# Pairs of three members moved from VectorE's products to weights scaled on the fly, with narrow gates and a 376-wide tail

**Trace summary.** The page is one execution under the profiler, slowest core; times in us unless marked ns, Lnnn a source line. Parts: engine busy times, 40 slices in busy tenths (PEclk is TensorE's granted clock), DMA queues, the critical chain, the costliest instruction groups (busy, mean ns, idle before and its releaser), DMA issues.

```text
span 868.7 us, 20305 instructions
## 1 busy us (share of the span) xinstructions
PE 732.3 (84%) x7438; PEld 288.2 (33%) x7438; DVE 839.5 (97%) x298; ACT 728.6 (84%) x2544; POOL 787.9 (91%) x462
## 2 busy tenths in 40 slices
PE   4888888888888888888898888888988888888886
PEld 1333333333333333333333333333333333333332
DVE  6999999999999999999999999999999999999997
ACT  4887789788889777898888797788898777978887
POOL 7999989899999899899999998999999898989992
PEclk9999999999999999999999999999999999999999
DMA  3112211111212111111121112122112121211431
GB/s 43 35 37 38 36 32 37 38 30 38 41 28 41 38 30 36 32 37 37 33 41 36 32 38 37 30 36 40 30 37 42 30 36 34 36 36 30 120 108 50
DMA packets 14493, 34.70 MB, mean 40 GB/s; under 512 B 6140, under 2 KB 6336, under 8 KB 14480
## 3 DMA queue, kind: packets, MB, share of 16 engines
q0 software_dynamic: 9216, 25.37, 16.5%
q1 hardware_dynamic: 5264, 9.18, 3.4%
HBM read 29.99 MB, written 4.48 MB: 40 GB/s over the span
## 4 chain that ended last, share of the span: by engine, by line
DVE 49%; issue 24%; PE 14%; ACT 11%; DVEq 1%; DMA 1%; ACTq 0%; POOL 0%
DVE pairs L361 49%; PE score L433 8%; ACT pairs L506 6%; PE score L426 4%; ACT hidden L540 2%; PE members L409 2%; ACT ringed L495 1%; ACT all_gates L526 0%; DMA gathered<-in_table_dram,soon_idx 0%; DVEq L158 0%; ACT ringed L496 0%; DVEq L355 0%; DMA raw_soon<-in_r_group_dram 0%; ACT firsts_table L490 0%; DVE last_sums L372 0%
## 5 line engine op out<-in xcount | busy, mean ns | idle before, releaser
L361 DVE TENSOR_TENSOR pairs<-members,ringed 128x3312 f32<-128x3312 f32 (+2 forms) x256 | 826.9, 3304 | 17.6 <-ACT ringed L496 17.4
L433 PE MATMUL score<-pairs,weights 128*32 128x376 f32 x6144 | 553.2, 507 | 49.6 <-ACT gates L522 45.1
L270 POOL TENSOR_TENSOR pairs<-ringed 128x2208 f32<-128x2208 f32 (+1 forms) x128 | 528.1, 4126 | 23.3 <-ACT ringed L496 21.3
L506 ACT ACTIVATE pairs<-ringed 128x47 f32<-128x47 f32 (+1 forms) x2048 | 472.6, 327 | 0.0
L433 PEld LDWEIGHTS score<-pairs,weights 128*32 128x32 f32 x6144 | 189.7, 114 | 329.4 <-issue 299.1
L252 POOL DMA_INDIRECT gathered<-in_table_dram,person_idx x186 | 180.5, 971 | 38.4 <-issue 32.8
L409 PE MATMUL members<-ident,gathered 128*128 128x128 f32 (+1 forms) x512 | 128.4, 303 | 75.3 <-DVE pairs L361 72.3
L540 ACT ACTIVATE hidden<-score,bias 128x1128 f32<-128x1128 f32 x127 | 152.6, 1202 | 18.8 <-PE score L433 17.9
L409 PEld LDWEIGHTS members<-ident,gathered 128*128 128x128 f32 (+1 forms) x512 | 70.7, 138 | 197.6 <-issue 146.9
L522 ACT ACTIVATE gates<-score,bias 128x1128 f32<-128x1128 f32 x31 | 37.2, 1201 | 106.9 <-PE score L426 106.9
L274 POOL TENSOR_TENSOR pairs<-ringed 128x184 f32<-128x184 f32 x128 | 76.5, 598 | 0.0
(11 more groups left out here) (63 smaller groups left out, 23.2 us busy)
## 6 DMA issues: line engine op xcount, KB each, us to landing
gathered<-in_table_dram,person_idx POOLq DMA_INDIRECT x186, 3.5
sum_rows<-hidden SPq DMA_DIRECT2D x124, 17.6 KB
gate_rows<-gates SPq DMA_DIRECT2D x31, 70.5 KB, 2.0
all_gates<-gate_rows SPq DMA_DIRECT2D x1, 1692.0 KB, 7.7
all_sums<-sum_rows SPq DMA_DIRECT2D x1, 1692.0 KB, 13.2
all_gates<-gate_rows SPq DMA_DIRECT2D x1, 493.5 KB, 4.3
all_sums<-sum_rows SPq DMA_DIRECT2D x1, 493.5 KB, 5.3
raw_rows<-in_r_group_dram SPq DMA_DIRECT2D x1, 96.0 KB, 2.4
```

Source lines behind the costliest of these rows:

```text
L270: nc.gpsimd.tensor_tensor(rows_of(q % 2, k0, ROWS + 1 - k0), repeated(ringed[:, q, :, HEADS:G], ROWS + 1 - k0), ring_from(q, k0, ROWS + 1 ...
L361: nc.vector.tensor_tensor(rows_of(q % 2, k0, nk), repeated(here[:, :, HEADS:G], nk), ring_from(q, k0, nk), ALU.mult).then_inc(done, 1)
L433: last = nc.tensor.matmul(score[CT * t:CT * (t + 1), q % 2, s, 0:SEG], weights[:, c, :], pairs[:, q % 2, c, t, s * SEG:(s + 1) * SEG], sta ...
L506: last = nc.scalar.activation(pairs[:, q % 2, c, t, col:col + G - 1 - a], ringed[:, q, u, a + 1:G], ACT.Copy, scale=ringed[:, q, u, a:a + 1])
```

**Starting point.**

- median of 3 runs: 870.02 us (867.8 to 870.47)
- profiled execution: 870.39 us, span 868.7 us
- TensorE matmul busy: 732.3 us (84%), 7438 instructions
- VectorE busy: 839.5 us (97%), 298 instructions
- ScalarE busy: 728.6 us (84%), 2544 instructions
- GpSimd busy: 787.9 us (91%), 462 instructions
- chain that ended last: VectorE 49%, issue 24%, TensorE 14%, ScalarE 11%

**Computes.**

```python
v = person_embed[group]                       # 512 x 48 x 256
iu, ju = np.triu_indices(48, k=1)             # 1128 pairs
e = v[:, iu, :] * v[:, ju, :]
h = sigmoid(einsum('bpd,dh->bph', e, W1) + b1)        # 30 hidden
a = sigmoid(einsum('bph,ho->bpo', h, W2) + b2)[..., 0]
a_hat = softmax(a, axis=1)
second = einsum('bpd,bp,d->b', e, a_hat, p)
y = sigmoid(first + second) * 2.0 - 1.0       # first: sum of first_embed over the group
```

**Modification.** Three members of each group (XH = 3) leave the ring, which has 43 members then. Their 47 + 46 + 45 pairs are no longer multiplied: VectorE multiplies the first-layer weights by each of the three members (two instructions per quad, 384 elements a partition each), and TensorE scores the members themselves with those weights, 24 matmuls of 45 to 47 columns per quad. Two other members remain ScalarE's heads. Rows are 43 wide, 21 of them: VectorE makes 14 or 15 (13 in the last step), GpSimd the rest; there is no half row. The third segment of products is 238 columns wide. Gates are made for two quads at a time into columns that the scores leave free, 94 wide: 24 matmuls for each half step, accumulated over the segments, and a read of 2 x 94 columns; they go out in six transfers. The last step's gates lie in 96 partitions by 376 columns. Mask building moves behind GpSimd's loop.

```diff
-    RN = G - HEADS
-    ROWS = RN // 2 - 1
-    HALF = RN // 2
+    LEAD = XH + HEADS
+    RN = G - LEAD
+    ROWS = (RN - 1) // 2
+    HALF = RN // 2 if RN % 2 == 0 else 0
...
-    ROWS_DVE = (16, 17, 16, 17)
-    ROWS_DVE_LAST = (16, 16, 16, 16)
+    ROWS_DVE = (14, 14, 14, 15)
+    ROWS_DVE_LAST = (13, 13, 13, 13)
...
+                        for c in range(CH):
+                            head = here[:, c * QB:(c + 1) * QB, 0:XH]
+                            nc.vector.tensor_tensor(
+                                scaled_w[:, q % 2, c, :, :, :],
+                                bass.AP(head.tensor, head.offset, list(head.ap) + [[0, CT]]),
+                                bass.AP(weights[:, c, :].tensor, weights[:, c, :].offset,
+                                        [weights[:, c, :].ap[0], [0, QB], [0, XH], [1, CT]]), ALU.mult)
                         for k0, nk, done in ((1, ROWS_FIRST, s_first_seg),
                                              (1 + ROWS_FIRST, rows_dve(n, q) - ROWS_FIRST, s_edve)):
...
+                def make_gates(h):
+
+                    for qq in range(PQ):
+                        for s in range(SEGS):
+                            for j in range(QB):
+                                at = s * SEG + j * QUARTER
+                                nc.tensor.matmul(gates_of[CT * j:CT * (j + 1), qq, :], gate_w[:, s, :],
+                                                 hidden[:, PQ * h + qq, at:at + QUARTER],
+                                                 start=(s == 0), stop=(s == SEGS - 1))
...
+                def make_head_scores(q):
+
+                    col = X_AT - (SEGS - 1) * SEG
+                    for a in range(XH):
+                        for c in range(CH):
+                            for t in range(QB):
+                                nc.tensor.matmul(score[CT * t:CT * (t + 1), q % 2, SEGS - 1, col:col + G - 1 - a],
+                                                 scaled_w[:, q % 2, c, t, a, :], ringed[:, q, c * QB + t, a + 1:G],
+                                                 start=(c == 0), stop=(c == CH - 1))
+                        col += G - 1 - a
...
                         pe.wait_ge(s_first_seg, quads_to(n, q))
-                        scored = [make_scores(q, 0)]
+                        first = make_scores(q, 0)
+                        make_head_scores(q)
...
+                        if half_before(n, q):
+                            pe.wait_ge(s_read, quads_to(n, q - 1))
+                            make_gates(half_before(n, q)[1])
                         pe.wait_ge(s_edve, quads_to(n, q))
```

More of the change, by code:

```diff
@@ L30, in group_scores_program @@
     PAIRS = G * (G - 1) // 2
+    XH = 3
     HEADS = 2
-    RN = G - HEADS
-    ROWS = RN // 2 - 1
-    HALF = RN // 2
+    LEAD = XH + HEADS
+    RN = G - LEAD
+    ROWS = (RN - 1) // 2
+    HALF = RN // 2 if RN % 2 == 0 else 0
     HALF_AT = ROWS * RN
     HEADS_AT = HALF_AT + HALF
+    X_AT = HEADS_AT + sum(G - 1 - XH - a for a in range(HEADS))
     RING = G + ROWS
@@ L61, in group_scores_program @@
     assert D == CH * P and PAIRS == SEGS * SEG and SEG <= 512 and GT * P == OB * G and 2 * QB * G == 3 * P and 1 + HID <= CT
-    assert STEPS * STEP_B == B and TILE_ROWS == STEPS * 2 * GT and HEADS_AT + 2 * G - 3 == PAIRS
+    assert STEPS * STEP_B == B and TILE_ROWS == STEPS * 2 * GT and X_AT + sum(G - 1 - a for a in range(XH)) == PAIRS
+    assert GATE_ROWS <= GATE_STRIDE and STEP_QUADS == 2 * PQ and 2 * SEG <= X_AT and SEG + QUARTER <= 512
     assert ROWS_FIRST < min(ROWS_DVE + ROWS_DVE_LAST) and max(ROWS_DVE + ROWS_DVE_LAST) < ROWS
@@ L99, in group_scores_program @@
         ringed = sb("ringed", [P, STEP_QUADS, U, RING])
-        pairs = sb("pairs", [P, 2, CH, QB, PAIRS])
+        pairs = sb("pairs", [P, 2, CH, QB, X_AT])
+        scaled_w = sb("scaled_w", [P, 2, CH, QB, XH, CT])
         hidden = sb("hidden", [P, STEP_QUADS, PAIRS])
-        gates = sb("gates", [P, PAIRS])
+        gates = sb("gates", [P, 2, PQ, QUARTER])
         all_sums = sb("all_sums", [P, FG, PAIRS])
         all_gates = sb("all_gates", [P, FG, PAIRS])
-        last_sums = sb("last_sums", [P, PAIRS])
+        last_gates = sb("last_gates", [TAIL, SEG])
+        last_sums = sb("last_sums", [TAIL, SEG])
         stat = sb("stat", [P, 5, FG])
-        DEN, RDEN, NUM, FIRST, TOTAL = range(5)
-        last_stat = sb("last_stat", [P, 3])
-        total_last = sb("total_last", [P, FG])
+        DEN, NUM, RDEN, FIRST, TOTAL = range(5)
+        last_stat = sb("last_stat", [TAIL, 2])
+        last_rden = sb("last_rden", [P, 1])
         result = sb("result", [FG, P])
@@ L113, in group_scores_program @@
         score = psum("score", [P, 2, SEGS, 512])
+        gates_of = score[:, 0, 0:PQ, SEG:SEG + QUARTER]
+        last_gates_of = members[0:TAIL, 0, P:P + SEG]
+        last_ratio = members[:, 1, 3 * P:3 * P + 2]
         s_soon, s_rows, s_const, s_w2 = sem("s_soon"), sem("s_rows"), sem("s_const"), sem("s_w2")
@@ L176, in is_last_quad, with half_before @@
             return is_last(n) and q == STEP_QUADS - 1
-        def gate_set(n):
-            return 0 if is_last(n) else 1
+        def half_before(n, q):
+            if q == 0 and not is_first(n):
+                return n - 1, 1
+            if q == PQ and not is_last(n):
+                return n, 0
+            return None
         def beyond(n, q):
@@ L204, in fetch_early @@
                 def fetch_early(steps_done, done, pieces):
-                    sp.wait_ge(s_gateout, 16 * steps_done)
+                    for s in s_gateout:
+                        sp.wait_ge(s, 16 * PQ * SEGS * steps_done)
                     for s in s_sumout:
@@ L212, in _, with store_gates @@
                 whole = P * (FG - 1)
+                def store_gates(n, h):
+                    for qq in range(PQ):
+                        quad_rows = gate_rows[bass.ds(STEP_B * n + QB * (PQ * h + qq), QB), :]
+                        for s in range(SEGS):
+                            part = quad_rows[:, s * SEG:(s + 1) * SEG].rearrange("t (j w) -> j t w", w=QUARTER)
+                            sp.dma_start(part, gates[s:P:GATE_STRIDE, h, qq, :]).then_inc(s_gateout[h], 16)
                 def step(n):
@@ L228, in step @@
                                          hidden[0:P:CT, q, :]).then_inc(s_sumout[q], 16)
[L229 to L234, removed]
+                        if half_before(n, q):
+                            store_gates(*half_before(n, q))
+                step(0)
+                with sp.Fori(1, EARLY_STEP) as n:
                     step(n)
@@ L238, in _ @@
                              for dst, rows in ((all_gates, gate_rows), (all_sums, sum_rows))])
-                step(STEPS - 2)
+                with sp.Fori(EARLY_STEP, STEPS - 1) as n:
+                    step(n)
                 step(STEPS - 1)
@@ L284, in _ @@
                     gather_odd(o)
-                nc.gpsimd.memset(spread[:, :], 0.0)
+                for n in range(STEPS):
+                    for q in range(STEP_QUADS):
+                        multiply(n, q)
+                        o = 2 * n + (q + 1) // 2 + 1
+                        if n == 0 and q == 1:
+                            pool.wait_ge(s_idx, 1)
+                        if 2 <= o < 2 * STEPS:
+                            (gather_even if q % 2 else gather_odd)(o)
                 nc.gpsimd.memset(group_of[:, :, :], 1.0)
-                nc.gpsimd.memset(oct_of[:, :], 1.0).then_inc(s_ident0, 1)
+                nc.gpsimd.memset(oct_of[:, :], 1.0)
+                nc.gpsimd.memset(spread[:, :], 0.0).then_inc(s_ident0, 1)
                 pool.wait_ge(s_ident0, 2)
-                nc.gpsimd.affine_select(out=spread[:, :], in_=spread[:, :], compare_op=ALU.not_equal, fill=1.0,
-                                        base=GATE_STRIDE * LATE, pattern=[[-GATE_STRIDE, P]], channel_multiplier=1)
                 groups8 = group_of[:, :, :].rearrange("p j (o g) -> p j o g", g=OB)
@@ L300, in _ @@
                                         pattern=[[OB, OCTS_BLOCK]], channel_multiplier=-1).then_inc(s_masks, 1)
[L301 to L308, removed]
+                last_of = spread[:, LATE:P].rearrange("p (q t) -> p q t", t=QB)
+                for s in range(SEGS):
+                    nc.gpsimd.affine_select(out=last_of, in_=last_of, compare_op=ALU.not_equal, fill=1.0, base=-CT * s,
+                                            pattern=[[-1, STEP_QUADS], [-GATE_STRIDE, QB]],
+                                            channel_multiplier=1).then_inc(s_ident0, 1)
+                    pool.wait_ge(s_ident0, 4 + s)
             @block.vector
@@ L430, in make_scores, with make_last_gates @@
+                def make_last_gates(q, s):
+                    return nc.tensor.matmul(last_gates_of[CT * s:CT * (s + 1), :], gate_w[:, q, :],
+                                            hidden[:, q, s * SEG:(s + 1) * SEG], start=(q == 0), stop=(q == STEP_QUADS - 1))
                 def make_scores(q, s):
```

(86 more changed lines are left out.)

121 lines of the change are left out of this document (68 added, 53 removed).

**Outcome.** New time over old: 1.0135, so slower.

| | before | after |
|---|---|---|
| median | 869.34 us (4 runs, 867.8 to 870.47) | 881.05 us (4 runs, 877.42 to 883.46) |
| ratio after to before | | 1.0135, 95% interval 1.0113 to 1.0157 |
| profiled execution | 870.39 us, span 868.7 us | 877.42 us, span 875.7 us |
| VectorE busy | 839.5 us (97%) | 810.3 us (93%) |
| GpSimd busy | 787.9 us (91%) | 820.9 us (94%) |

What follows compares the result with a forecast made beforehand. VectorE and GpSimd were taken to bound the loop at about 6.45 us per quad against 6.6, saving 128 x 0.15 = 19 us, plus about 2 us in the tail: 850 us, 8 times in 10 between 830 and 900.

Steps and rivals of the forecast that it cites:

- the one way up that was described: TensorE in the loop: narrow weight loads do not overlap, 38 ns or more each, about 7.1 us per quad, 930 us; slower 0.30.
- GpSimd's price: GpSimd per quad in the loop: 2,322 elements at 2.03 ns, 4.7 us for 4.13 + 0.60, so it stays at 6.4.
- The gathers with their gaps: GpSimd's 180.5 + 38.4 us in the loop, spread over 128 quads within its 6.4 us per quad.
- VectorE: Loop: 5,670 elements at 1.05 ns, 5.95 us, plus four instructions' fixed part, 6.15 to 6.4 us per quad.
- TensorE, the doubt: TensorE in the loop: at 25 ns per narrow instruction a quad needs about 6.3 us, just under the pace.
- ScalarE: its saving: ScalarE in the loop: it loses most of a 1.2 us read per step.
- The tail: After the last score: less to read, exponentiate and sum in a narrower tail, about 2 us saved.

**Why the prediction was wrong.**

The prediction had the kernel 2% faster, at 850 us (830 to 900), with VectorE and GpSimd allowing 6.45 us a quad. It came out 1.35% slower, at 881.05 us. The direction was wrong; that the range held the time is luck, since the one way up that was described is a slow TensorE, which did not come.

**Main cause: GpSimd became the bound, at 6.66 us a quad.** In the trace of the changed kernel GpSimd works through a step in 26.65 us with no wait for any engine, TensorE waits 109.4 us for its products and VectorE 51.1 us for the scores behind them. With one row in three of four quads given back to VectorE and all else as changed, the kernel took 853.4 us, 0.985 of the kernel before: the 28 us between that and 881.05 us are what these rows cost on GpSimd. Against the 6.4 us a quad of the forecast, 6.66 us make some 33 us over 128 quads, about the whole miss of 31 us.

**The step that failed** is GpSimd's price: the forecast took its products at 4.7 us a quad, in place of 4.13 + 0.60 us, and so left it at 6.4 us with its gathers. Two sizes in it were off.

- The products measured (3 x 5.07 + 4.33) / 4 = 4.885 us a quad. Taking the old mean of 2.03 ns an element was a fair reading of the old rows: narrower rows at the old distances cost 0.33 us + 1.87 ns an element, which would make 4.67 us. The changed kernel pays 0.21 us more, 27 us over 128 quads. The reason is neither the width of 43, nor the packed or odd layout, nor VectorE's new instructions: with the scaling left out the products still took 5.06 and 4.32 us. With 43 members in the ring, 21 rows and the new shares, GpSimd's two factors lie 15 to 21 places apart in the ring, where they lay 17 to 22 places apart. In a variant of the kernel before, with rows of 43 and only the factors' places changed from quad to quad, 6 rows went from 4.17 us (17 to 22) to 4.32 (16 to 21) and 4.45 us (15 to 20). For 7 rows the change from 17 to 23 to 15 to 21 is 4.97 to 5.08 us, and the other 0.14 us above the line is not explained.
- The gathers with their gaps were taken as (180.5 + 38.4) / 128 = 1.71 us a quad. That spreads 186 gathers over 128 quads, where a step of the loop holds 6 for 4 quads, and leaves small gaps out: the step shows 7.15 us of them, 1.79 us a quad. So GpSimd's floor before was 6.46 us, as a step of 25.83 us without a wait shows, where the forecast's sum gives 6.43 and was written 6.4. At the old price of the products (4.67 us) it would have stayed at 6.46 us, an estimate.

By the trace's own count, from 868.7 to 875.7 us: GpSimd's first product starts 2.9 us earlier (11.4 for 14.2 us, the masks moved behind the loop); from it to the end of the last product takes 8.7 us more; the tail takes 1.2 us more. The 8.7 us are +23.2 us of products (627.8 for 604.6), -20.8 us of waiting in front of them (2.5 for 23.3), and the remaining 6.3 us, worked out as the rest: the row product and the half product used to overlap by some 0.05 us a quad. So GpSimd's waits all but vanished, and its longer products took more than that.

The profiled execution is 7 us slower and the medians 11.7 us. The rest lies between executions of the changed kernel (877.4 to 883.5 us). Traces of two variants of it, one without the scaling and one without the narrow matmuls after the first step, point to the start: with the masks moved, GpSimd's first products fall beside VectorE's making of the gate weights, and a small VectorE instruction that started just after such a product lasted 4.9 us, as long as the product. The profiled execution of the changed kernel escaped this by 0.02 us (its last such instruction started at 11.36 us, the product at 11.38 us); that its slower ones did not is likely, and not traced.

**VectorE: right.** Forecast 6.15 to 6.4 us a quad; gapless quads took 6.08 us with 14 rows and 6.43 us with 15, and the two scaling instructions 0.55 us each. Its gain turned into a wait for scores.

**TensorE, the doubt: no part of it.** Forecast at 25 ns for each narrow instruction, with 38 ns as the way to a slower kernel; they took 14 ns, and started 10 ns apart, which is what the forecast had by their columns alone. With the narrow matmuls left out after the first step the kernel took 886.8 us, no less than with them. The one way to a slower kernel that the prediction described was on the wrong engine.

**ScalarE: its saving was overstated, without effect.** Forecast to lose most of a 1.2 us read per step; the read became two of 0.41 us, so a third of it went. In the loop hardly anything waits for ScalarE now, where TensorE had waited 45.1 us for that read.

**The tail: wrong by 3 us.** Forecast about 2 us less, measured 1.2 us more from the end of GpSimd's last product. The masks now made behind the loop end 4.8 us after that product, and TensorE waits 2.4 us for them, on the chain that ended last; without that wait the tail would be some 1.2 us shorter than before, an estimate.

**What to carry to other kernels.**

Where two engines share one stream of work within a few per cent, price both from a gapless stretch of the timeline, not from busy shares: GpSimd showed 91% and had next to no room: 23.3 us of waits in all. When a change relieves one of them and also redraws the work of the other, measure the second one's product in its new shape and operand places before choosing the split; here one row in three quads of four decided between 1.35% slower and 1.5% faster. And look at who waits for nobody after the change: that engine is the bound, whichever engine got the most new instructions. Work moved out of one engine's start also moves what follows it: here it brought GpSimd's first products beside VectorE's set-up.

**What the runs showed that was not expected.**

- GpSimd's product of two 32-bit operands from one ring depends on the distance between their starts: 48 runs of 43 elements (6 rows for 4 groups and 2 halves) took 4.17 us at distances 17 to 22, 4.32 us at 16 to 21 and 4.45 us at 15 to 20. The pitch of the rows and an odd pitch of the ring made no difference beyond 0.02 us, and the width none beyond its elements.
- A small VectorE instruction could last as long as the GpSimd product that it started beside: 4.94 us for 32 x 4 elements, 0.15 to 0.40 us where no product ran. At the end of the changed kernel a VectorE copy of 128 x 192 elements took 3.73 us beside GpSimd's last product, and 0.25 us in the kernel before, where none ran.
- The Trainium skill, page "GPSIMD Engine Reference", section "3.1 Elementwise — side-by-side cycle accounting", gives 4497 ns for a two-input 32-bit addition of 2048 elements and one price per element. Here products of 2,064 elements took 4.17 to 4.45 us, 2.02 to 2.16 ns an element against the 2.20 ns that the page's figure makes, and one price does not describe it.
- 48 narrow matmuls of 45 to 47 columns, in turn on four 32-column parts, took 0.68 us with their weight loads: 14 ns each, with starts 10 ns apart.
- The mean granted clock of TensorE (as a share of its upper level, 2.4 GHz) differed between kernels: 0.936 to 0.949 with the narrow matmuls left out, 0.966 to 0.976 in the changed kernel, 0.996 to 0.997 with 15 rows on VectorE in every quad. In the last TensorE's work is that of the changed kernel, only its waits are shorter (86.7 us in place of 116.7 us in front of the wide matmuls).
